# A graph network layer in one kernel: seeds, tables, one norm and drains placed elsewhere, the fourth update split ahead of the next scan

### Which function is being tuned?

```python
ef  = silu(edge_attr @ We1 + be1) @ We2 + be2          # 5000 x 512
msg = ef * x[dst]
agg = segment_sum(msg, src, 10000)
y   = x + silu(agg @ Wn1 + bn1) @ Wn2 + bn2
out = layernorm(x + y)                                 # no scale or shift
```

### What was edited?

The load of be2 moves from GpSimd's queue to ScalarE's, behind that of `dst`; its first two seeds go ahead of the splits of We2, and the first two tiles of layer 2 are done chunk by chunk together. In the last two rounds a seed moves into the round before. VectorE's one-hot tables of round 0 stand one step later each. Of Wn1's low parts GpSimd makes one (two before), VectorE three, at other places. The last plain unit's two norm steps become one. Of the nine drains of GpSimd four remain, and its wait for the plain stores stands later in block 1. VectorE makes the fourth low part of the update ahead of the next block's first scan, in all blocks but the first.

```diff
+    STEP_TICK[PLAIN - 1]["late"] = STEP_TICK[PLAIN - 1]["norm"]
@@ sync: before load_msgs(1)
-            sp.wait_ge(s["wn1_low"], C // 2)
-            sp.wait_ge(s["wn1_low_pool"], C // 2)
+            sp.wait_ge(s["wn1_low"], C - 1)
+            sp.wait_ge(s["wn1_low_pool"], 1)
@@ gpsimd
-            nc.gpsimd.dma_start(be2_row[:, :], be2.rearrange("(o h) -> o h", o=1).broadcast_to([P, H])
-                                ).then_inc(s["be2_in"], 16)
...
-                    if m == ROUNDS - 2 and 0 < j <= C // 2:
-                        pool.wait_ge(s["wn1_high"], j)
+                    if m == ROUNDS - 2 and j == 1:
+                        pool.wait_ge(s["wn1_high"], 1)
...
             for m in range(BLOCKS):
-                if m == 1:
-                    for u in range(PLAIN - RING, PLAIN):
-                        wait_base_landed(pool, u)
                 if m:
                     rstd_out(m - 1, 0)
                 base_step(tick_of(m, 0, True))
                 if m + 1 < BLOCKS:
                     gather_own(m + 1)
                 base_step(tick_of(m, 1, True))
+                if m == 1:
+                    for u in range(PLAIN - RING, PLAIN):
+                        wait_base_landed(pool, u)
...
-                if m < BLOCKS - 1:
+                if m == 0 or BLOCKS - 5 < m < BLOCKS - 1:
                     pool.drain()
@@ scalar
+            act.dma_start(dst_int[:, :], dst.rearrange("(p t) -> p t", t=RT)).then_inc(s["dst_in"], 16)
+            act.dma_start(be2_row[:, :], be2.rearrange("(o h) -> o h", o=1).broadcast_to([P, H])
+                          ).then_inc(s["be2_in"], 16)
             act.dma_start(be1_col[:, :], be1).then_inc(s["be1_in"], 16)
-            act.dma_start(dst_int[:, :], dst.rearrange("(p t) -> p t", t=RT)).then_inc(s["dst_in"], 16)
...
+            act.wait_ge(s["be2_in"], 16)
+            put_be2(0)
+            put_be2(1)
             for c in range(2):
                 act.wait_ge(we2_in[c], 16)
                 nc.scalar.activation(we2_hi[:, c, :], we2_raw[:, c, :], ACT.Copy).then_inc(s["we_hi"], 1)
...
-                if m:
+                if 0 < m < ROUNDS - 2:
                     put_be2(tick_of(m, 1))
...
                     split_late(0)
+                if m == ROUNDS - 2:
+                    put_be2(tick_of(m + 1, 1))
                 if more:
                     base_step(tick_of(m, 2))
+                if m == ROUNDS - 3:
+                    put_be2(tick_of(m + 1, 1))
@@ tensor: layer2; second_high now does one chunk k
                 if (m, j) == (0, 0):
-                    second_high(0, 0)
-                    second_high(0, 1)
+                    for k in range(C):
+                        second_high(0, 0, k)
+                        second_high(0, 1, k)
@@ vector, round 0 and the last
                 if m == 0:
-                    edge_hots(1)
                     dve.wait_ge(s["mid_split"], 1)
...
-                        edge_hots(2)
+                        edge_hots(1)
...
-                    edge_hots(3)
+                    edge_hots(2)
...
                     hidden_low(m + 1, 3)
+                if m == 0:
+                    edge_hots(3)
...
                     low_late(1)
+                    low_wn1(1)
+                    low_wn1(2)
                 message_step(m, 3)
...
-            low_wn1(2)
+            low_wn1(3)
             low_late(2)
...
             scan(0, 0)
-            low_wn1(3)
@@ vector, every block
                 base_step(tick_of(m, 2, True))
-                if more:
-                    scan(m + 1, 0)
                 if m:
                     update_low(m, 3)
                 if more:
+                    scan(m + 1, 0)
                     scan(m + 1, 1)
```

More of the change, by code:

```diff
@@ L523, in _ @@
                         base_step(tick)
-                    if m == ROUNDS - 2 and 0 < j <= C // 2:
-                        pool.wait_ge(s["wn1_high"], j)
-                        nc.gpsimd.tensor_tensor(wn1_lo[:, j - 1, :], wn1_raw[:, j - 1, :],
-                                                wn1_hi[:, j - 1, :].bitcast(F32), ALU.subtract
-                                                ).then_inc(s["wn1_low_pool"], 1)
+                    if m == ROUNDS - 2 and j == 1:
+                        pool.wait_ge(s["wn1_high"], 1)
+                        nc.gpsimd.tensor_tensor(wn1_lo[:, 0, :], wn1_raw[:, 0, :], wn1_hi[:, 0, :].bitcast(F32),
+                                                ALU.subtract).then_inc(s["wn1_low_pool"], 1)
                     if (m, j) == (0, J - 1):
@@ L704, in _ @@
             act.wait_ge(s["be1_in"], 16)
[L705 to L711, removed]
+            for c in range(C):
+                hidden_high(0, c)
             for c in range(C):
@@ L855, in layer2, with second_high @@
                 if (m, j) == (0, 0):
-                    second_high(0, 0)
-                    second_high(0, 1)
+                    for k in range(C):
+                        second_high(0, 0, k)
+                        second_high(0, 1, k)
                 elif (m, j) != (0, 1):
-                    second_high(m, j)
+                    for k in range(C):
+                        second_high(m, j, k)
                 second_low(m, j)
-            def second_high(m, j):
+            def second_high(m, j, k):
                 n = J * m + j
-                pe.wait_ge(s["z_seeded"], n + 1)
+                if k == 0:
+                    pe.wait_ge(s["z_seeded"], n + 1)
+                if j == 0:
+                    pe.wait_ge(s["h_hi_ready"], C * m + k + 1)
+                if n == 0:
+                    pe.wait_ge(s["we_lo"], k + 2)
                 w, bank = slice(RP * j, RP * j + RP), z_bank[n % 2][0:RP, :]
                 hi = act_hi[:, m % 2, :, w]
[L867 to L873, removed]
+                pe.matmul(bank, hi[:, k, :], we2_lo[:, k, :], start=False, stop=False, skip_group_check=True)
+                pe.matmul(bank, hi[:, k, :], we2_hi[:, k, :], start=False, stop=False, skip_group_check=True)
             def second_low(m, j):
@@ L1112, in _ @@
                 first_turned(c)
-            pe.wait_ge(s["wn1_low_pool"], C // 2)
+            pe.wait_ge(s["wn1_low_pool"], 1)
             for k in range(C):
-                if k >= 2:
-                    pe.wait_ge(s["wn1_low"], k - 1)
+                if k:
+                    pe.wait_ge(s["wn1_low"], k)
                 first_hi(k)
```

### Where does the old version spend its time?

One profiled execution on the slowest core, in us unless ns is written; L12 is line 12 of the kernel. 1 busy time (PEld: TensorE's weight loads), 2 busy tenths in 40 slices (PEclk: granted clock), 3 DMA queues, 4 the chain that ended last, 5 costly groups with the idle time before them and its releaser, 6 DMA issues.

```text
span 441.0 us, 6544 instructions
## 1 busy us (share of the span) xinstructions
PE 419.3 (95%) x2076; PEld 335.7 (76%) x2076; DVE 360.9 (82%) x856; ACT 307.3 (70%) x561; POOL 287.0 (65%) x261
## 2 busy tenths in 40 slices
PE   6889999999999998989999999999999999999992
PEld 4677888888876766757877878787888888887972
DVE  4996878988999889795969697896969697977763
ACT  6663667978968779465495958767685959586652
POOL 6878378888888868580047385765747476747365
PEclk9999999999999999999999999999999999999997
DMA  7696668799999998698479847465555563414121
GB/s 236 188 298 183 139 212 241 218 310 291 316 317 309 375 337 256 157 293 327 132 231 400 300 141 275 137 214 182 188 206 187 169 196 137 155 60 153 56 106 60
DMA packets 47224, 95.79 MB, mean 217 GB/s; under 512 B 16769, under 2 KB 21121, under 8 KB 44374
## 3 DMA queue, kind: packets, MB, share of 16 engines
q1 hardware_dynamic: 19668, 50.59, 34.1%
q0 software_dynamic: 27104, 44.77, 33.0%
q10 hardware_dynamic: 418, 0.02, 0.1%
HBM read 59.00 MB, written 42.02 MB: 229 GB/s over the span
## 4 chain that ended last, share of the span: by engine, by line
PE 48%; DVE 19%; issue 10%; ACT 8%; DMA 7%; POOL 6%; POOLq 1%; DVEq 0%; SPq 0%; ACTq 0%
PE y_bank L1062 5%; PE y_bank L1067 5%; PE y_bank L1063 5%; PE z_bank L872 4%; PE z_bank L882 4%; PE z_bank L873 4%; PE z_bank L1100 3%; PE z_bank L1095 3%; PE z_bank L1096 3%; DMA base<-in_x 3%; DVE base L1206 3%; POOL out_rows L557 3%; DVE rows L1165 2%; DVE act_lo L1138 2%; PE s_bank L1037 2%
## 5 line engine op out<-in xcount | busy, mean ns | idle before, releaser
L1138 DVE TENSOR_TENSOR act_lo<-silu,act_hi 128x500 fp32r<-128x500 f32 (+2 forms) x80 | 53.3, 677 | 40.2 <-ACT silu L788 28.8
L872 PE MATMUL z_bank<-we_lo,act_hi 128*125 128x512 f32 x160 | 65.1, 407 | 5.0 <-ACT z_bank L631 4.3
L476 POOL DMA_INDIRECT msg_rows<-rows,pos_int x37 | 51.3, 1386 | 19.4 <-issue 15.3
L436 POOL DMA_INDIRECT rows<-in_x,dst_int x40 | 54.7, 1368 | 13.2 <-issue 11.5
L873 PE MATMUL z_bank<-we_hi,act_hi 128*125 128x512 f32 x160 | 63.0, 394 | 0.0
L680 ACT ACTIVATE base<-base,base_shift,base_rstd 128x512 f32<-128x512 f32 (+1 forms) x79 | 59.8, 812 | 3.9 <-DVE base_shift L1259 3.9
L776 ACT ACTIVATE act_hi<-agg_T 128x512 fp32r<-128x512 f32 (+1 forms) x40 | 24.9, 622 | 52.0 <-DVE agg_T L1470 52.0
L1062 PE MATMUL y_bank<-act_hi,wn_lo 128*128 128x512 f32 (+1 forms) x152 | 59.4, 391 | 1.5 <-ACT silu L788 1.5
L1063 PE MATMUL y_bank<-act_hi,wn_hi 128*128 128x512 f32 (+1 forms) x152 | 59.0, 388 | 0.0
L557 POOL DMA_INDIRECT out_rows<-rows,store_index x40 | 42.4, 1059 | 13.6 <-issue 10.8
L493 POOL DMA_INDIRECT rows<-in_x,own_index x40 | 44.0, 1099 | 11.1 <-issue 10.5
(11 more groups left out here) (216 smaller groups left out, 1045.6 us busy)
## 6 DMA issues: line engine op xcount, KB each, us to landing
base<-in_x SPq DMA_DIRECT2D x19, 1024.0 KB, 7.3
out_rows<-base SPq DMA_DIRECT2D x11, 1024.0 KB, 8.2
msgs<-msg_rows SPq DMA_DIRECT2D x8, 1024.0 KB, 8.8
attr<-in_edge_attr SPq DMA_DIRECT2D x10, 250.0 KB, 7.8
base<-in_L_gnn_We SPq DMA_DIRECT2D x4, 256.0 KB, 5.6
base<-in_L_gnn_Wn SPq DMA_DIRECT2D x1, 1024.0 KB, 5.3
msg_rows<-squares SPq DMA_DIRECT2D x1, 1024.0 KB, 6.5
msgs<-in_L_gnn_Wn SPq DMA_DIRECT2D x1, 1024.0 KB, 12.0
```

The costliest lines, as they stand in the source:

```text
L436: pool.indirect_dma_start(out=rows[0:RP, xd_slot(m), j, :], out_offset=None, in_=x, in_offset=bass.IndirectOffsetOnAxis(ap=dst_int[:, J * ...
L872: pe.matmul(bank, hi[:, k, :], we2_lo[:, k, :], start=False, stop=False, skip_group_check=True)
L1138: nc.vector.tensor_tensor(target, whole, high.bitcast(F32), ALU.subtract).then_inc(s[name], 1)
```

### What were the times without the change?

| | before |
|---|---|
| median of three runs | 443.31 us |
| the profiled execution's own time | 442.77 us |
| its span in the profile | 441.0 us |
| TensorE matmul, busy | 419.3 us (95%), 2076 instructions |
| VectorE, busy | 360.9 us (82%) |
| ScalarE, busy | 307.3 us (70%) |
| GpSimd, busy | 287.0 us (65%) |

### What did the forecast say?

TensorE was taken to bound the kernel nearly everywhere, busy 419.3 of 441.0 us. Gains of 1.5 + 0.5 + 0.5 + 1.2 = 3.7 us were to bring 443.3 to about 439.6 us, range 437.0 to 443.0.

### Faster or slower?

The edit hardly moved the run time (-0.32%).

| | before | after |
|---|---|---|
| median | 443.91 us (22 runs) | 443.0 us (441.45 to 444.13, 22 runs) |
| ratio after to before | | 0.9968 (0.9952 to 0.9983) |
| the profiled execution's own time | 442.77 us | 441.45 us |
| its span | 441.0 us | 439.7 us |
| TensorE matmul, busy | 419.3 us | 419.5 us |

The account below looks back on a forecast made before the run.

Parts of the forecast that it names:

- The sum of the first half: Work before the second half: gains of 1.5 us for message-bank seeds, 0.5 us for the opening and 0.5 us between scans.
- the seeds: Last two rounds: seeds ahead of ScalarE's weight-split and square work shorten TensorE's 4.3 us of waits; 1.5 us credited.
- the start: Kernel's opening: two opening groups interleaved and the bias row asked for earlier; gain of 0.5 us.
- the handover to the second half: Between the first two scans: one weight split leaves, and a GpSimd split moves into a VectorE gap; about 0.5 us.
- the case, faster or slower by at most 0.5%: Whole kernel: time within 0.5% of before, chance 0.24, against 0.68 for faster and 0.08 for slower.
- GpSimd's idling at a drain is off the path and adds nothing of its own: GpSimd's 5.19 us idle at a drain: off the path, though its late rstd pushes VectorE; no gain added.
- The early split takes TensorE's waits for act_lo away: The updates: the early fourth split removes TensorE's waits for act_lo, 0.7 us and some tenths more.
- Updates counted at 1.2 us: Updates: last plain unit's normalization ahead of out squares delaying a silu (1.0 us), plus early fourth split; 1.2 us counted.
- the way to the other side: Early seeds hold ScalarE's queue about 2 us in each of two rounds, reordered loads lose some tenths: 445.6 us.

### Why was the prediction right about the side and wrong about the size?

**The main cause.** Two parts of the change won about 0.9% and the others gave about 0.55% back, so a gain of 1.4 us was left where 3.7 us had been summed. With GpSimd's drains of blocks 1 to 5 away and the fourth low part early, and nothing else changed, the old kernel took 441.65 us, 0.9913 of its time (0.9883 to 0.9944); the whole change measured 0.9968 (0.9952 to 0.9983). The other parts (seeds, start, Wn1's low parts, the plain unit's norm, the wait for the plain stores) taken together raised the ratio three times: from 0.9913 to 0.9968 with the pair, from 0.9963 to 1.0018 with the drains away alone, from 1.0107 to 1.0177 with the split early alone. Each interval is about as wide as such a step, but all three point the same way, and in the first and the third the two intervals do not overlap.

**The sum of the first half.** This step failed, and it is why the gain fell short: the seeds, the start and the handover to the second half had been counted as gains of 1.5, 0.5 and 0.5 us. Together with the plain unit's norm and the wait for the plain stores they cost some 2.4 us (an estimate: 0.0055, the step from 0.9913 to 0.9968, of 443.91 us). Which of them lost it stays open. Block 1 began 2.09 us later in the changed kernel's profile (220.17 for 218.08 us), but in the profiles of the three other kernels whose work up to there is that of before it began at 218.79, 219.22 and 220.20 us, and in the two others with all the changes up to there at 221.49 and 220.19 us. So much of the 2.09 us can be scatter.

**Luck.** The measured 443.0 us lies at the upper edge of the forecast range of 437.0 to 443.0 us, and the gain of 0.32% in the case, faster or slower by at most 0.5%, that had been given a chance of 0.24. That the side was right is in part luck: with GpSimd's drains of blocks 1 to 5 put back, the rest of the change, which holds all that had been credited with a gain, made the kernel slower, 451.8 us, 1.0177 (1.0140 to 1.0214).

**GpSimd's idling at a drain is off the path and adds nothing of its own.** This step failed too, in the other direction, and it is the largest miss: the prediction said that the late root pushes VectorE, but added nothing for it. It went by GpSimd's idle time, and not by what the engines behind it lost. In blocks 2 to 6, ahead of the reciprocal root (out_rstd), GpSimd idled for 4.67 to 5.19 us at the drain; with the drains away it idled 0.26 us in block 2 and 0.83 us in the four others. VectorE's out_shift waits for that root at the head of its queue, 8.9 us in eight cases before, 4.9 us in four after:

```profile
DVE out_shift L1545 <- POOL out_rstd L548: 4.9, 4, 2.7
```

What stands behind it on VectorE, two units' sums, two low parts and the scans, came later, and TensorE got each block's act_lo, the low part of the update, later. With the drains away alone the old kernel took 0.9963 of its time, and blocks 2 to 6 fell from between 24.02 and 24.50 us to 23.86 us each, 1.85 us in sum; block 7, whose root still came behind a drain, gave 1.10 us of it back. In the changed kernel the same drains are worth more, from 1.0177 with them to 0.9968 without. The excess of these blocks was hardly to be seen in the list of TensorE's waits, which has 0.34 us in block 2, 0.28 us in block 3 and nothing in blocks 4 to 6; the length of a block shows it. Without the drains GpSimd's gathers and stores come earlier too, and no run moved the root without them; that it is the root which counts is read from out_shift's waits. The Trainium skill, PSUM — Partial Sum Buffer, section Engine vs sequencer instructions, says that the queues of ScalarE, VectorE and GpSimd are strictly first in, first out, and that a drain waits until its engine is idle altogether: by that rule, what GpSimd has behind a drain waits for the drain, and the trace agrees, with 4.87 us of idling ahead of the root in block 4 before and 0.83 us after. What the drain itself waited for in these 4.87 us, in which GpSimd has no instruction in the trace, no run shows.

**The early split takes TensorE's waits for act_lo away.** The fourth low part of the update ahead of the next block's first scan was to do that. It was right only where the drains are gone. Alone it made the old kernel slower, 448.74 us, 1.0107: it lengthens by 0.56 us (3.69 to 4.25 us) what VectorE does between the late root and the next scan. VectorE's waits for the root then grew from 8.9 to 16.6 us. In the timeline the chain closes: scan, ScalarE's splits and norms, GpSimd's stores, the drain, the root, out_shift, and the scan again. With drains in it that chain is longer than TensorE's own 23.86 us, and each half microsecond on it lengthens the block; this reading of why it grew is argued from the timeline. With the drains away the split paid, mostly in blocks 1 and 7: put back late in the changed kernel, it cost 1.66 and 0.65 us there and the kernel took 444.02 us.

**Updates counted at 1.2 us**, for the early split and the last plain unit's norm, which moves out of the way of a silu. The trace gave 3.4 us from block 1's start to the end (+2.09 to -1.3 us). The silu wait of 1.05 us in block 1 and the waits for act_lo went, as had been said; what had not been counted is the excess of blocks 2 to 6. With the drains away and the split early, but the norm in its old place, TensorE still waited 0.81 us for that silu and block 1 took 24.95 us, where it took 23.97 us in the changed kernel.

**Seeds counted at 1.5 us**, for two seeds (the bias row that ScalarE writes into a message bank) moved into the round before. This term was lost. In the last two rounds TensorE waited 1.09 and 1.88 us for a seed before, and 2.75 us once after; where the 1.09 us had been it waited 0.51 us for VectorE's low part of the edge attributes. So the earlier of the two moves worked in part; the later did what had been named as the way to the other side: the seed stood 1.53 us at the head of ScalarE's queue, and the seed after it ran at 177.30 us in place of 175.76. With that one seed back in its old place the changed kernel took 441.91 us, 0.9933 (0.9904 to 0.9962); that is lower than the whole change, but not by more than the intervals.

**Start counted at 0.5 us**, for the bias row asked for earlier and the first two tiles of layer 2 done together. Nothing came. VectorE was busy 9.00 of 9.00 us from 18 to 27 us before and after. TensorE ran without a gap there, and then waited 2.5 us in one piece for the last one-hot table; its counting matmuls resumed at 32.03 us, 31.86 us before. The prediction itself said that VectorE does the same tables in another order; that should have set this term to zero.

**Handover counted at 0.5 us**, for low parts of Wn1 taken from between the first two scans. Block 0's layer 3 began 1.63 us later. 0.96 us of that were there already when the late tiles' matmuls began (184.44 for 183.48 us); the rest is the last quarter of the messages, for which TensorE waited 1.64 us (0.64 us in two waits before). The split of Wn1 that stood between the scans is gone, but the load ended last. A wait of that length for the messages is in this profile alone: with the drains put back, or the split put back late, TensorE waited 1.1 us for act_hi at that place.

### What carries over to other kernels?

An idle stretch of an engine off the path is judged by who waits for the next thing that engine makes: look at the consumer's waits and at the length of one period of the loop, not only at the bound engine's list of waits. Two parts of a change can have opposite signs apart and together, so try the pair beside each part. A step that is moved ahead in an in-order queue takes its own wait with it, and makes it the wait of all that stands behind, as the 1.53 us of the moved seed show.

### What did the runs show of the hardware that was not expected?

In the changed kernel's profile the granted clock of TensorE fell to its lower level, 1.2 of 2.4 GHz, for about 3.5 us right behind the 1.64 us wait for the messages. The stretch, with the granted clock at 0.50 (third figure from the end), and the timeline there:

```profile
194.00:197.40 3.40, 3.40 (x10) 2.72 (x9) 3.40 (x6) 2.46 (x4) 2.60 (x4) 0.50 0.90 272
...
193.56 0.72 PE L1057 MATMUL s_bank<-ident,msgs 128*128 128x128 f32 x4 [1.64 <-DMA msgs<-msg_rows]
193.97 0.74 PE L1082 MATMUL y_bank<-act_hi,wn_lo 128*128 128x512 f32 x1
194.51 0.63 PE L1083 MATMUL y_bank<-act_hi,wn_hi 128*128 128x512 f32 x1
194.93 0.63 PE L1082 MATMUL y_bank<-act_hi,wn_lo 128*128 128x512 f32 x1
...
197.47 0.40 PE L1082 MATMUL y_bank<-act_hi,wn_lo 128*128 128x512 f32 x1
197.71 0.39 PE L1083 MATMUL y_bank<-act_hi,wn_hi 128*128 128x512 f32 x1
```

Eight matmuls took 3.50 us (193.97 to 197.47), where the next eight took 1.87 us by the timeline, so this cost about 1.6 us of the 2.1 us by which block 1 began late. A window below the full clock between 174 and 204 us is in six of the eight profiles, also in two kernels whose first half is unchanged: the old kernel with the early split alone (0.72 from 174 to 180 us), and with the early split and the drains away (0.72 there, and 0.79 from 192 to 198 us). These two waited 1.85 and 1.87 us for the seed in the last round. It is in neither the kernel before nor the one with the drains away alone, although these waited 1.88 and 1.89 us in the same round. So one profile can carry a microsecond or two that is not the change's, and the ratios above, not the spans, decide.
